# Gated graph network, one core: the first graph loaded by halves on two queues, the adjacency prepared by halves, one weight turned inside the first aggregation

## The diff under test

Graph 0 of the first group is loaded as two halves of the partitions, one issued by SyncE and one by ScalarE, the latter ahead of adj, u3 and u5 on ScalarE's queue. `adj` is turned half by half into two different PSUM banks, with a semaphore count for each half, and its `hi` and `lo` are made half by half. The warming transposes of the identity become float32r matmuls on a constant tile that VectorE fills at the start, some of them tied to waits; the six spare ones go. The aggregation of graph 0 starts after the u3 turns, and u5 is turned between its hi and its lo matmuls.

```diff
--- before.py
+++ after.py
@@ -64,9 +64,8 @@
         MATS = ("adj", "u3", "u5", "w4", "w3", "w5")
         sources = {"adj": adj, "u3": u3_w, "w3": w3_w, "w4": w4_w, "w5": w5_w, "u5": u5_w}
         folded = ("w4", "w3", "w5")
-        paired = ("adj", "u3", "u5")
+        on_state = ("u3", "u5")
         WARM_TURNS = 10
-        SPARE_TURNS = 6
         rows = {m: sb(f"rows_{m}", [P, 2, sources[m].shape[1]]) for m in MATS}
         hi = {m: sb(f"{m}_hi", [P, 2, 256], F32R) for m in MATS}
         lo = {m: sb(f"{m}_lo", [P, 2, 256], F32R) for m in MATS}
@@ -74,6 +73,8 @@
         bias_cols = sb("bias_cols", [P, 5, KC])
         gate_bias = sb("gate_bias", [P, 4, KC])
         table_warm = sb("table_warm", [P, 1])
+
+        filler = sb("filler", [P, 2 * P], F32R)
         eps_tile = sb("eps_tile", [P, RC])
         minus_half = sb("minus_half", [P, RC])
         minus_one = sb("minus_one", [P, RC])
@@ -129,6 +130,7 @@
         stored = [sem(f"stored{s}") for s in range(STREAMS)]
         consts_set = sem("consts_set")
         blank_set = sem("blank_set")
+        filler_set = sem("filler_set")
         identity_set = sem("identity_set")
         folded_sum = {m: sem(f"{m}_folded_sum") for m in folded}
         mat_turned = {m: sem(f"{m}_turned") for m in MATS}
@@ -213,6 +215,10 @@
         def place(j):
             return j % STREAMS, (j // STREAMS) % STEPS
 
+        def adj_half(k):
+
+            return z_ps[0][:, 0:256] if k == 0 else r_ps[0][:, 256:512]
+
         def prep_bank(m):
             return (*z_ps, *r_ps[::-1], *agg_ps)[MATS.index(m)]
 
@@ -242,8 +248,8 @@
             def load_mat(m):
                 sp.dma_start(rows[m][:], sources[m].rearrange("(p c) k -> p c k", c=2)).then_inc(mat_loaded[m], 16)
 
-            for b in range(GB):
-                sp.dma_start(x_in[0][:, NC * b:NC * (b + 1)], x_groups[0][:, b]).then_inc(first_x_loaded[b], 16)
+            sp.dma_start(x_in[0][0:P // 2, 0:NC], x_groups[0][0:P // 2, 0]).then_inc(first_x_loaded[0], 16)
+            sp.dma_start(x_in[0][:, NC:RC], x_groups[0][:, 1]).then_inc(first_x_loaded[1], 16)
             load_mat("w4")
             for s in range(STREAMS):
                 sp.sem_inc(stored[s], 16)
@@ -376,6 +382,7 @@
 
         @block.scalar
         def _(act):
+            act.dma_start(x_in[0][P // 2:P, 0:NC], x_groups[0][P // 2:P, 0]).then_inc(first_x_loaded[0], 16)
             act.dma_start(rows["adj"][:], adj.rearrange("(p c) k -> p c k", c=2)).then_inc(mat_loaded["adj"], 16)
             act.dma_start(rows["u3"][:], u3_w.rearrange("(p c) k -> p c k", c=2)).then_inc(mat_loaded["u3"], 16)
             act.dma_start(rows["u5"][:], u5_w.rearrange("(p c) k -> p c k", c=2)).then_inc(mat_loaded["u5"], 16)
@@ -467,6 +474,11 @@
                     act.wait_ge(ln_scale_done, STREAMS * i + (1 + j - STEPS))
                     normalise(j - STEPS)
 
+            def adj_hi():
+                for k in range(2):
+                    act.wait_ge(mat_turned["adj"], k + 1)
+                    nc.scalar.activation(hi["adj"][:, k], adj_half(k), ACT.Copy).then_inc(mat_hi_set["adj"], 1)
+
             def mat_hi(m):
                 act.wait_ge(mat_turned[m], 1)
                 nc.scalar.activation(hi[m][:].rearrange("p k o -> p (k o)"), prep_bank(m)[:],
@@ -491,7 +503,7 @@
                     act.wait_ge(state_lo_done, count(q, c))
                     nc.scalar.activation(first_state(q, c), by_quadrant(banks[c][:]), ACT.Relu).then_inc(h0_t_saved, 1)
 
-            mat_hi("adj")
+            adj_hi()
             first_nat_hi(0)
             mat_hi("u3")
             first_nat_hi(1)
@@ -526,6 +538,7 @@
 
         @block.vector
         def _(dve):
+            nc.vector.memset(filler[:].bitcast(F32), 0.5).then_inc(filler_set, 1)
             nc.vector.memset(table_warm[:], 0.0).then_inc(blank_set, 1)
 
             def layernorm_stats(s, loads):
@@ -651,6 +664,12 @@
                 if last_step and more:
                     first_state_lo(q + 1, back)
 
+            def adj_lo():
+                for k in range(2):
+                    dve.wait_ge(mat_hi_set["adj"], k + 1)
+                    nc.vector.tensor_tensor(lo["adj"][:, k], adj_half(k), hi["adj"][:, k].bitcast(F32),
+                                            ALU.subtract).then_inc(mat_lo_set["adj"], 1)
+
             def mat_lo(m):
                 dve.wait_ge(mat_hi_set[m], 1)
                 nc.vector.tensor_tensor(lo[m][:].rearrange("p k o -> p (k o)"), prep_bank(m)[:],
@@ -694,7 +713,7 @@
                                                    ALU.max, ALU.subtract).then_inc(state_lo_done, 1)
 
             halves = [range(NC * b, NC * (b + 1)) for b in range(GB)]
-            dve.wait_ge(first_x_loaded[0], 16)
+            dve.wait_ge(first_x_loaded[0], 32)
             first_stats(0, halves[0])
             first_var_eps(1, 0, halves[0])
             dve.wait_ge(first_x_loaded[1], 16)
@@ -702,7 +721,7 @@
             first_shift(1, 0, halves[0])
             first_stats(0, halves[1][1:])
             first_var_eps(2, 0, halves[1])
-            mat_lo("adj")
+            adj_lo()
             relu_nat_lo(0, 0)
             first_shift(2, 0, halves[1])
             dve.wait_ge(mat_loaded["w4"], 16)
@@ -875,6 +894,14 @@
                     pe.wait_ge(cand_done, count(q - 1, o))
                     open_cand(q, o)
 
+            def turn_adj():
+                pe.wait_ge(mat_loaded["adj"], 16)
+                for k in range(2):
+                    for o in range(2):
+                        part = rows["adj"][:, o].rearrange("p (f c) -> p c f", c=KC)[:, k]
+                        mm = pe.transpose(adj_half(k)[:, P * o:P * (o + 1)], part, identity[:])
+                    mm.then_inc(mat_turned["adj"], 1)
+
             def turn_mat(m):
                 if m in folded:
                     pe.wait_ge(folded_sum[m], 1)
@@ -882,7 +909,7 @@
                     pe.wait_ge(mat_loaded[m], 16)
                 for k in range(2):
                     for o in range(2):
-                        if m in paired:
+                        if m in on_state:
                             part = rows[m][:, o, 0:D].rearrange("p (f c) -> p c f", c=KC)[:, k]
                         else:
                             part = rows[m][:, o, P * k:P * (k + 1)]
@@ -895,6 +922,7 @@
                 cols_b = slice(N * b, N * (b + 1))
                 for c in range(NC):
                     rc = NC * b + c
+                    pe.wait_ge(mat_hi_set["adj"], c + 1)
                     if c == 0:
                         pe.wait_ge(first_nat_hi_done, b + 1)
                     else:
@@ -903,9 +931,10 @@
                         pe.matmul(agg_ps[d][:, cols_b], nat_hi[0][:, rc, P * d:P * (d + 1)], hi["adj"][:, c],
                                   start=rc == 0, stop=False, skip_group_check=True)
                 if b == 0:
-                    pe.wait_ge(mat_lo_set["adj"], 1)
+                    turn_mat("u5")
                 for c in range(NC):
                     rc = NC * b + c
+                    pe.wait_ge(mat_lo_set["adj"], c + 1)
                     for d in range(KC):
                         pe.matmul(agg_ps[d][:, cols_b], nat_hi[0][:, rc, P * d:P * (d + 1)], lo["adj"][:, c],
                                   start=False, stop=False, skip_group_check=True)
@@ -929,16 +958,21 @@
 
             def keep_warm(turns):
                 for n in range(turns):
-                    pe.transpose(agg_ps[1][:, 0:P], identity[:], identity[:])
-
+                    pe.matmul(agg_ps[1][:, 0:2 * P], filler[:, 0:P], filler[:], start=True, stop=True)
+
+            pe.wait_ge(filler_set, 1)
+            keep_warm(WARM_TURNS)
+            pe.wait_ge(first_x_loaded[0], 32)
+            keep_warm(1)
+            pe.wait_ge(first_stats_done, 1)
+            keep_warm(1)
+            pe.wait_ge(first_stats_done, NC)
+            keep_warm(1)
             pe.wait_ge(identity_set, 1)
-            keep_warm(WARM_TURNS)
-            turn_mat("adj")
+            turn_adj()
+            pe.wait_ge(first_inv_std_done, 1)
+            keep_warm(1)
             turn_mat("u3")
-            keep_warm(SPARE_TURNS)
-            pe.wait_ge(first_scale_done, 1)
-            turn_mat("u5")
-            pe.wait_ge(mat_hi_set["adj"], 1)
             first_aggregate_hi(0)
             pe.wait_ge(centred_done, 1)
             turn_first_rows(0, 0, cand_ps)
```

## What the kernel has to compute

```
h = jnp.maximum(_layernorm(x, axis=-1), 0.0)
...
for _ in range(T):                                  # T = 3
    a_in = jnp.einsum('nm,bmd->bnd', in_mat, h)     # in_mat = out_mat = adj
    a_out = jnp.einsum('nm,bmd->bnd', out_mat, h)
    av = jnp.concatenate([a_in, a_out], axis=-1)
    z = jax.nn.sigmoid(_lin(av, w3_w, w3_b) + _lin(h, u3_w, u3_b))
    r = jax.nn.sigmoid(_lin(av, w4_w, w4_b) + _lin(h, u3_w, u3_b))
    hv = jnp.tanh(_lin(av, w5_w, w5_b) + _lin(r * h, u5_w, u5_b))
    h = (1.0 - z) * h + z * hv
return x + h
```

## Where the time went without the edit

| | |
|---|---|
| time, median of 3 runs | 826.59 us (826.23 to 827.24) |
| the profiled execution's own time | 826.3 us |
| its span | 824.5 us |
| TensorE (PE) busy | 817.9 us, 99% of the span |
| VectorE (DVE) busy | 669.4 us, 81% |
| ScalarE (ACT) busy | 544.4 us, 66% |
| GpSimd (POOL) busy | 45.8 us, 6% |
| chain of work that ended last | PE 98%, DVE 1%, DMA 1% |
| DMA | 91.71 MB, mean 111 GB/s |

### Its profile

How to read it: one execution, slowest core, us unless ns; L and a number is a source line. 1 busy time by engine, 2 the same in 40 slices (tenths; PEclk the granted TensorE clock), 3 DMA queues, 4 the chain that set the end, 5 groups by cost and what they waited for, 6 DMA issues and landing times.

```text
span 824.5 us, 12114 instructions
## 1 busy us (share of the span) xinstructions
PE 817.9 (99%) x4120; PEld 685.9 (83%) x4120; DVE 669.4 (81%) x1118; ACT 544.4 (66%) x936; POOL 45.8 (6%) x82
## 2 busy tenths in 40 slices
PE   8999999999999999999999999999999999999997
PEld 7888888888888888888888888888888888888886
DVE  6888888888788878888788787888888788887776
ACT  5766667576666667666766577566766567666664
POOL 4111000110001100011000110001100011000000
PEclk9999999999999999999999999999999999999999
DMA  4242344224432343433434334343342433423213
GB/s 166 54 126 77 115 150 135 85 76 127 153 127 76 101 128 128 127 94 90 147 102 128 103 116 131 108 127 112 92 137 92 136 119 102 127 90 111 81 52 103
DMA packets 58750, 91.71 MB, mean 111 GB/s; under 512 B 6512, under 2 KB 38000, under 8 KB 58736
## 3 DMA queue, kind: packets, MB, share of 16 engines
q1 hardware_dynamic: 58160, 90.60, 35.8%
q10 hardware_dynamic: 576, 0.92, 0.3%
HBM read 51.12 MB, written 40.37 MB: 111 GB/s over the span
## 4 chain that ended last, share of the span: by engine, by line
PE 98%; DVE 1%; DMA 1%; ACT 0%; issue 0%; ACTq 0%; DVEq 0%
PE z_ps L757 11%; PE z_ps L763 11%; PE z_ps L759 11%; PE cand_ps L757 11%; PE cand_ps L763 11%; PE cand_ps L759 11%; PE r_ps L757 5%; PE r_ps L763 5%; PE r_ps L759 5%; PE agg_ps L784 5%; PE agg_ps L783 5%; PE agg_ps L787 5%; DMA rows_u<-in_L_gnn_u_w_dram 1%; DVE h_t L742 0%; DVE cand L739 0%
## 5 line engine op out<-in xcount | busy, mean ns | idle before, releaser
L420 ACT ACTIVATE r_gate<-r_gate,gate_bias 128x512 f32<-128x512 f32 x96 | 68.8, 724 | 106.4 <-DVE r_gate L586 106.4
L586 DVE TENSOR_TENSOR r_gate<-r_ps,shared 128x512 f32<-128x512 f32 x96 | 65.4, 687 | 54.7 <-PE r_ps L763 54.6
L411 ACT ACTIVATE agg_hi<-agg_ps 128x512 fp32r<-128x512 f32 x96 | 57.4, 599 | 66.2 <-PE agg_ps L787 66.2
L783 PE MATMUL agg_ps<-adj_hi,nat_hi 128*128 128x256 f32 x376 | 96.4, 280 | 0.0
L784 PE MATMUL agg_ps<-adj_lo,nat_hi 128*128 128x256 f32 x376 | 96.3, 279 | 0.0
L566 DVE TENSOR_TENSOR cand<-z_gate,cand 128x512 f32<-128x512 f32 x94 | 64.6, 688 | 30.7 <-ACT cand L405 30.7
L405 ACT ACTIVATE cand<-cand_ps,gate_bias 128x512 f32<-128x512 f32 x94 | 63.3, 690 | 36.7 <-PE cand_ps L763 36.7
L415 ACT ACTIVATE shared<-z_ps 128x512 f32<-128x512 f32 x96 | 57.1, 595 | 44.9 <-PE z_ps L763 44.9
L596 DVE TENSOR_TENSOR rh_lo<-r_gate,rh_hi 128x1024 fp32r<-128x1024 f32 x48 | 58.8, 1225 | 24.7 <-ACT rh_hi L426 24.2
L759 PE MATMUL z_ps<-state_hi,u_lo 128*128 128x512 f32 x192 | 76.1, 396 | 0.0
L759 PE MATMUL z_ps<-agg_hi,w_lo 128*128 128x512 f32 x192 | 76.0, 396 | 0.0
(11 more groups left out here) (143 smaller groups left out, 1853.8 us busy)
## 6 DMA issues: line engine op xcount, KB each, us to landing
h_scratch<-h_blocks SPq DMA_DIRECT2D x244, 128.0 KB, 2.4
h_rows<-h_scratch SPq DMA_DIRECT2D x47, 512.0 KB, 3.2
x_out<-in_x_dram SPq DMA_DIRECT2D x16, 512.0 KB, 4.7
x_in<-in_x_dram SPq DMA_DIRECT2D x15, 512.0 KB, 5.1
out_dram<-x_out SPq DMA_DIRECT2D x15, 512.0 KB, 2.8
h_t<-h_scratch SPq DMA_DIRECT2D x14, 512.0 KB, 3.3
rows_w<-in_L_gnn_w_w_dram SPq DMA_DIRECT2D x3, 512.0 KB, 6.6
x_in<-in_x_dram SPq DMA_DIRECT2D x2, 256.0 KB, 3.9
```

The lines of the kernel that those rows point to most:

```text
L420: nc.scalar.activation(r_gate[:, c], r_gate[:, c], ACT.Sigmoid, bias=gate_bias[:, 1, c:c + 1]).then_inc(r_done, 1)
L586: nc.vector.tensor_tensor(r_gate[:, c], r_ps[c][:], shared[:, c], ALU.add).then_inc(r_pre_done, 1)
L783: pe.matmul(dst, nat_hi[s][:, rc, cols_d], hi["adj"][:, c], start=c == 0, stop=False)
```

## Timing with the edit

The edit hardly moved the run time (+0.31%).

The changed kernel takes 829.02 us (median of 19 runs, 827.99 to 831.21) against 826.75 us for the kernel before (19 runs, 826.18 to 827.39): a ratio of 1.0031, 95% interval 1.0024 to 1.0037. It is slower by about 2.3 us. The profiled execution of the changed kernel took 829.99 us, with a span of 828.2 us, so it shows some 1 us more of the loss than the median run has.

What follows compares the result with a forecast made beforehand. TensorE, busy for 99% of the span, was taken as the bound, so only its start could move. A gain of 0.15 to 1.0 us, taken as 0.4, from 826.59 gave 826.2 us, range 825.3 to 827.1.

Steps and rivals of the forecast that it cites:

- unbroken work: TensorE's work from the first aggregation, without a gap until the tail; the change was to move only its start, at 8.99 us.
- 128 KB more stand ahead of the matrices: On ScalarE's queue, half of graph 0 goes before adj, u3 and u5; 256 KB in all at 400 GB/s, 0.6 us.
- u5's arrival: u5's load on ScalarE's queue, landing at about 8.05 us before and forecast near 8.6, with lo matmuls starting at about 9.3.
- the missing spare turns: Six TensorE turns before the u5 turns, 1.28 us, taken away; if u5 were there, what follows comes 0.8 to 1.0 sooner.
- the strongest way to the other side: At the start, fillers run out before adj lands and TensorE idles, then runs slow: about 828.3 us; slower had chance 0.04.
- the slow pace: TensorE's turns and first products staying at the u3 turns' pace (1.13 against 0.73 us for u5) for some 3 us more.
- the size of the delay: Later landing of u3 and u5 behind graph 0's half: 0.6 us, so u3 near 6.4 and u5 near 8.6 us.
- the fast pace: TensorE around the first aggregation: u5 turns in 0.73 us and the aggregation's first four matmuls in 0.48 us.

## Review

### Why the prediction was wrong

The forecast was 826.2 us, a range of 825.3 to 827.1, and a chance of 0.92 for no change beyond 0.2%. The kernel took 829.02 us, 0.31% more than before.

**The main cause is the split load of graph 0.** It stands ahead of adj, u3 and u5 on ScalarE's queue, and TensorE's unbroken work can't begin without them. In the changed kernel's profiled execution u3 landed 3.45 us later than before, TensorE's first state product started 3.69 us later and the span was 3.7 us longer. With graph 0 loaded whole by SyncE again and all else as changed, the kernel took 826.33 us, 0.9993 of before (0.9984 to 1.0003); with the split load put alone into the kernel before, it took 830.33 us against 826.77. One of these takes the loss away, the other brings it without the rest of the change.

**What was right.** The prediction said that only the start of the unbroken work can move, and the two traces bear this out. It also saw that 128 KB more stand ahead of the matrices, that u5's arrival limits what the missing spare turns can give, and it named the outcome as the strongest way to the other side: TensorE idle until adj lands and slow after it, 828.3 us, with a chance of 0.04 for a loss of over 0.2%. That figure comes within 0.7 us of the measured one, but it leans on the slow pace, and the late loads were the larger part.

**The step that failed is the size of the delay.** The prediction took the 128 KB ahead of the matrices as 256 KB at a rate of 400 GB/s that both queues share, 0.6 us, and so had u3 at 6.4 and u5 at 8.6 us. In the changed kernel's profiled execution they landed at 9.25 and 11.2, 3.45 and 3.15 us later than before; in two other executions with the same loads u3 landed at 8.5 and 9.46. The sum also had the u5 turns and the matmuls around them at the fast pace, and they were slow, another 1.49 us. Four things are in the late landings, and they overlap, so they don't add up:

- The issue. ScalarE spent 0.57 us on the half load and 0.85 on adj behind it, where adj had taken 0.40; u3 was issued at 2.22 instead of 1.17 us, 1.05 later. The prediction left the issues out. With halves of 128 partitions each (split by nodes) the issues took 0.40 and 0.46.
- The rate. From 3.0 to 5.8 us the DMA engines moved 309 GB/s instead of 412. In the four traces with half loads of 64 partitions and w4 queued behind them it was 269 to 334, in the three with 128 partitions throughout 385 to 412. So it goes with this form; what in the form causes it no run shows.
- The stragglers. A load is complete with the last of its 16 shares. The first shares of adj landed 0.7 us later than before, about the prediction's 0.6, though adj was also issued 0.6 us later, which it had left out; the last share landed 2.5 us later. Before, the 16 lay within 0.3 us, in the changed kernel within 2.1, and with the split load alone in the kernel before within 2.6. With halves of 128 partitions it was 0.15, though in a quick execution. The prediction had all shares come together. Why some fall behind no run shows.
- The split between the queues. The prediction gave each queue half of the rate. From 2.2 to 5.8 us SyncE's queue moved 292 packets and 0.70 MB, ScalarE's 233 and 0.42 MB: more packets, and larger ones, as w4's rows on SyncE's queue are 4 KB a partition and adj's and u3's are 2 KB. With w4 issued only after adj had landed, ScalarE's queue moved 0.76 MB of the same total, adj's shares lay within 1.0 us, and the kernel took 827.18 us, 1.8 less than the changed kernel. w4 was in flight in the kernel before too, so it is a condition of the loss and not its cause.

The Trainium skill, page "DMA: Bandwidth & Descriptors", section "Queues, rings and completion order", says that each DMA engine takes turns between the queues packet by packet. By that rule a queue with larger packets gets more bytes, and the trace agrees in part: the bytes went that way (0.70 and 0.42 MB), but the packets that the profile counts weren't equal in number either (292 and 233). Its section "Rules for kernel authors" advises against two transfers to disjoint partition halves, since both use the same 16 engines, and for one transfer of 128 partitions. The measured times agree: with SyncE issuing the two halves the kernel took 829.29 us, with one whole load 826.33.

**The slow pace of TensorE was in the prediction as a risk, and it came true.** In the changed kernel the first aggregation's matmuls took 0.21 us each (0.85 for four) up to 14.1 us, where the kernel before had 0.12 from 8.99 on. By these durations, for 256 columns, the first is the 1.2 GHz level and the second the 2.4 GHz one. The granted-clock column reads 1.00 in both stretches, so here only the durations show it. Ahead of it TensorE had been idle from about 5.2 to 7.1 us and again for 0.86 before u3. The slow groups added 1.49 us in the profiled execution. With 32 more filler matmuls they took 0.48 again, but the kernel still took 828.42 us, only 0.6 less, with intervals that overlap: TensorE then waited for u5. The pace is the smaller part. It isn't a consequence of the late loads alone: with the loads on time the u5 turns and the next groups took 0.85, 1.01 and 0.79.

**Why the rest of the change brings so little.** Without the split load the first aggregation starts 1.15 us earlier, at 7.84, but the u5 turns (0.85) now stand behind that start and the groups at the lower level take longer. It could have started earlier still. The filler matmuls ahead of adj's turns wait for graph 0 and its statistics, so with adj there at the same time as before its turns began at 5.50 instead of 4.53 us and u3's at 6.99 instead of 5.84, though u3 had landed at 5.8. No run takes these waits out, and graph 0's own operand for the aggregation was ready only at about 7.5. In the profiled execution the first state product was 0.55 us later than before; the median of ten runs was 0.4 us lower, and the interval holds 1.

**What stays open.** Splitting graph 0 by nodes, with 128 partitions in each half, took 828.87 us as well, though its trace has the short issues and nearly the full rate; that trace is of its quickest execution, and why the others were slower isn't known. So it is shown that the split over the two queues costs the time, and that the 64-partition form has long issues, a low rate and stragglers; how the loss divides between the form and the place on the queue is not. With both 64-partition halves on SyncE's queue the matrices came early and graph 0 itself came at 6.05 instead of 4.3 us, for 829.29 us: the form alone, against the 826.33 us of one whole load on that queue, is enough for a loss of that size.

### What to carry to other kernels

When a load is moved to another queue, write down for each queue what then stands behind it, and ask which of these loads the bounding engine waits for first; a gain of 0.5 us on one input (graph 0 was there at 3.8 instead of 4.3) was paid here with 2.5 to 3.5 us on the next three. Count the issue times and the size of the rows on the other queue, not only the bytes, and look at when the last share of a load lands, not the first. If the critical loads share the engines with a large one that is needed late, try holding the large one back: it gave 1.8 us in the changed kernel, and wasn't tried in the kernel before.

### What the runs showed of the hardware

- Issuing a DMA of 64 partitions took 0.57 us, where one of 128 partitions and twice the bytes took 0.38 to 0.42; an adj load issued right behind such a half took 0.85 us, against 0.46 behind a half of 128 partitions and 0.40 as the first.
- On one queue, two loads of 64 partitions were slower than one of 128: graph 0 was complete 5.3 us after the first issue instead of 3.6, beside the same adj load. On two queues they were complete after 3.1 us, and the loads behind them paid.
- Behind 64-partition halves on two queues the 16 shares of adj landed over 2.1 to 2.6 us (three traces), behind whole loads over 0.3 to 0.4 (two traces).
- The times were also less steady: 19 runs of the changed kernel spread over 3.2 us, 19 of the kernel before over 1.2.
